# Graph-attention stage: the attention-weight tiles become the stationary operand of TensorE, head features plus a column of row weights the moving one

### What is the reference?

```python
Wh = jnp.einsum('nf,hfd->hnd', x, W)             # 8 heads, 2048 rows, 64 features
e_src = jnp.einsum('hnd,hd->hn', Wh, a1)
e_dst = jnp.einsum('hnd,hd->hn', Wh, a2)
e = jax.nn.leaky_relu(e_src[:, :, None] + e_dst[:, None, :], 0.2)
e = jnp.where(adj[None] > 0, e, -9e15)
att = jax.nn.softmax(e, axis=-1)                 # 8 x 2048 x 2048
h = jnp.einsum('hnm,hmd->hnd', att, Wh)
h = jax.nn.elu(h)
enc = jnp.transpose(h, (1, 0, 2)).reshape(x.shape[0], -1)
out = jax.nn.relu(enc @ W1.T + b1)               # then W2, W3, W4
```

### Which lines change?

The tile of attention weights becomes the stationary operand, 128 x 128 at a time, and `Wh` of the head with a 65th column is what moves: ones, which the existing scaling of `Wh` by `amp` turns into `amp`. Output rows are then graph rows, on partitions: 64 features and the row's sum beside them. Seven such 65-column results share a PSUM bank, which a matmul of zeros with one contraction row clears when a pass begins to use it. `add_up` and the way of the sums through DRAM go. VectorE inverts the sums from `raw`, ScalarE scales each 128 x 64 block (VectorE in the last pass), the ELU works on rows, and TensorE transposes the result, which ScalarE copies to `encT`. The weights ring still has three steps, but TensorE frees it and waits on it by head.

```diff
-        Wh = hold("Wh", [P, HEADS, NT, HID])
+        Wh = hold("Wh", [P, HEADS, NT, HID + 1])
...
+            nc.gpsimd.memset(Wh[:, :, :, HID:HID + 1], 1.0)
...
-    RING, DEEP = 6, 3
-    pieces = [[(lo, hi)] for _, lo, hi in passes[:LAST]] + [[(c, c + C) for c in range(passes[LAST][1], N, C)]]
-    first_piece = [sum(len(p) for p in pieces[:q]) for q in range(Q)]
-    banks = [2 * n // 4 for n in chunks]
-    first_bank = [sum(banks[:q]) for q in range(Q)]
-    sums_dram, inv_dram = ([nc.dram_tensor(f"{n}{q}_scratch", [2, hi - lo], F32).ap() for q, (_, lo, hi) in enumerate(passes)]
-                           for n in ("sums", "inv"))
+    blocks = [(hi - lo) // P for _, lo, hi in passes]
+    RING, DEEP, FIT = 5, 3, 512 // AUG
+    banks = [-(-2 * n // FIT) for n in blocks]
+    first_bank = [sum(banks[:q]) for q in range(Q + 1)]
+    first_chunk = [sum(chunks[:q]) for q in range(Q + 1)]
+    ACC_USES = first_bank[Q]
...
-        encT, low, spread = sb("encT", [P, PAIRS, N]), sb("low", [P, N]), sb("spread", [P, N])
-        sums_sb, inv_sb = sb("sums_sb", [P, 2, C]), sb("inv_sb", [P, 2 * N // P])
+        encT = sb("encT", [P, PAIRS, N])
+        raw, inv = sb("raw", [P, 2 * N // P, AUG]), sb("inv", [P, 2 * N // P])
+        enc, low = sb("enc", [P, N // P, 2, HID]), sb("low", [P, N // P, 2, HID])
         b1, b2, b3 = sb("b1", [P, 2]), sb("b2", [P, 1]), sb("b3", [P, 2])
+        zeros, zeros_set = sb("zeros", [1, FIT * AUG]), sem("zeros_set")
         acc = [scope.enter_context(nc.psum_tensor(f"e_acc{b}", [P, C], F32)) for b in range(RING)]
+        psT = scope.enter_context(nc.psum_tensor("e_psT", [P, C], F32))
...
-            def turn_sums(q):
-                n = chunks[q]
-                for b in range(banks[q]):
-                    sp.wait_ge(s_emptied, first_bank[q] + b + 1)
-                    there = (sums_dram[q][b].rearrange("(c n) -> c n", n=C) if banks[q] == 2 else
-                             sums_dram[q].rearrange("e (c n) -> (e c) n", n=C))
-                    sp.dma_start(there, sums_sb[0:P:32, b, :]).then_inc(sums_out, 16)
-                sp.wait_ge(sums_out, 16 * (first_bank[q] + banks[q]))
-                wide = 2 * n * C // P
-                flat = lambda ap: ap.rearrange("e (r w) -> (e r) w", w=wide)
-                sp.dma_start(inv_sb[:, 0:wide], flat(sums_dram[q])).then_inc(sums_in, 16)
-                sp.wait_ge(inv_done, q + 1)
-                sp.dma_start(flat(inv_dram[q]), inv_sb[:, 0:wide]).then_inc(inv_out, 16)
-                sp.wait_ge(inv_out, 16 * (q + 1))
-                if q:
-                    sp.wait_ge(scaled, first_piece[q])
-                for e in range(2):
-                    sp.dma_start(spread[e * HID:(e + 1) * HID, 0:n * C], inv_dram[q][e].partition_broadcast(HID)).then_inc(spread_in, 16)
 
...
             def empty(q):
+                units = 2 * blocks[q]
+                if q:
+                    act.wait_ge(scaled, q)
+                for b in range(banks[q]):
+                    part = slice(b * FIT, min((b + 1) * FIT, units))
+                    use = first_bank[q] + b
+                    if b + 1 < banks[q]:
+                        act.wait_ge(acc_filled, use + 1 - q)
+                    else:
+                        act.wait_ge(prob_used, 2 * NT * (q + 1))
+                    nc.scalar.copy(raw[:, part, :], acc[use % RING][:, 0:(part.stop - part.start) * AUG].rearrange("p (u d) -> p u d", d=AUG))\
+                        .then_inc(acc_emptied, 1)
+
+            def normalise(q):
+                act.wait_ge(inv_done, q + 1)
+                if q:
+                    act.wait_ge(t_filled, first_chunk[q])
+                for e in range(2):
+                    for n in range(blocks[q]):
+                        u = e * blocks[q] + n
+                        one = nc.scalar.activation(enc[:, n, e, :], raw[:, u, 0:HID], ACT.Copy, scale=inv[:, u:u + 1])
+                one.then_inc(scaled, 1)
+
+            def elu(q):
+                part = slice(0, blocks[q])
+                act.wait_ge(scaled, q + 1)
+                if q:
+                    act.wait_ge(enc_done, q)
+                nc.scalar.activation(low[:, part], enc[:, part], ACT.Relu, scale=-1.0).then_inc(neg_done, 1)
+                act.wait_ge(neg_done, q + 1)
+                nc.scalar.activation(low[:, part], low[:, part], ACT.Exp, scale=-1.0).then_inc(low_done, 1)
+
+            def turned(q, c):
                 p, lo, _ = passes[q]
-                for b in range(banks[q]):
-                    act.wait_ge(s_filled, 4 * (first_bank[q] + b + 1))
-                    if q:
-                        act.wait_ge(sums_out, 16 * first_bank[q])
-                    nc.scalar.copy(sums_sb[:, b, :], psS[(first_bank[q] + b) % 2][:, :]).then_inc(s_emptied, 1)
-                for c in range(chunks[q]):
-                    use = first_use[q] + c
-                    act.wait_ge(acc_filled, 2 * (use + 1) - q - (c + 1 == chunks[q]))
-                    if c + 1 == chunks[q]:
-                        act.wait_ge(prob_used, NT * (q + 1))
-                    nc.scalar.copy(encT[:, p, lo + c * C:lo + (c + 1) * C], acc[use % RING][:, :]).then_inc(acc_emptied, 1)
-
-            def elu(q):
-                p = passes[q][0]
-                for n, (lo, hi) in enumerate(pieces[q]):
-                    k = first_piece[q] + n
-                    act.wait_ge(scaled, k + 1)
-                    if q:
-                        act.wait_ge(enc_done, first_piece[q])
-                    nc.scalar.activation(low[:, lo:hi], encT[:, p, lo:hi], ACT.Relu, scale=-1.0).then_inc(neg_done, 1)
-                    act.wait_ge(neg_done, k + 1)
-                    nc.scalar.activation(low[:, lo:hi], low[:, lo:hi], ACT.Exp, scale=-1.0).then_inc(low_done, 1)
+                act.wait_ge(t_filled, first_chunk[q] + c + 1)
+                nc.scalar.copy(encT[:, p, lo + c * C:lo + (c + 1) * C], psT[:, :]).then_inc(t_emptied, 1)
 
...
+                if q < LAST:
+                    normalise(q)
...
+                if q < LAST:
+                    for c in range(chunks[q]):
+                        turned(q, c)
...
             def invert(q):
-                wide = 2 * chunks[q] * C // P
-                dve.wait_ge(sums_in, 16 * (q + 1))
-                nc.vector.reciprocal(inv_sb[:, 0:wide], inv_sb[:, 0:wide]).then_inc(inv_done, 1)
-
-            def normalise(q):
-                p, first, _ = passes[q]
-                dve.wait_ge(spread_in, 32 * (q + 1))
-                dve.wait_ge(acc_emptied, first_use[q] + chunks[q])
-                for lo, hi in pieces[q]:
-                    nc.vector.tensor_tensor(encT[:, p, lo:hi], encT[:, p, lo:hi], spread[:, lo - first:hi - first],
-                                            ALU.mult).then_inc(scaled, 1)
+                units = 2 * blocks[q]
+                dve.wait_ge(acc_emptied, first_bank[q + 1])
+                nc.vector.reciprocal(inv[:, 0:units], raw[:, 0:units, HID]).then_inc(inv_done, 1)
 
             def finish_elu(q):
-                p = passes[q][0]
-                for n, (lo, hi) in enumerate(pieces[q]):
-                    dve.wait_ge(low_done, first_piece[q] + n + 1)
-                    nc.vector.scalar_tensor_tensor(out=encT[:, p, lo:hi], in0=low[:, lo:hi], scalar=1.0, in1=encT[:, p, lo:hi],
-                                                   op0=ALU.subtract, op1=ALU.max).then_inc(enc_done, 1)
+                part = slice(0, blocks[q])
+                dve.wait_ge(low_done, q + 1)
+                nc.vector.scalar_tensor_tensor(out=enc[:, part], in0=low[:, part], scalar=1.0, in1=enc[:, part],
+                                               op0=ALU.subtract, op1=ALU.max).then_inc(enc_done, 1)
 
...
-                            dve.wait_ge(prob_used, n - DEEP + 1)
+                            dve.wait_ge(prob_used, 2 * (n - DEEP) + e + 1)
...
-                    if q and j == 4:
+                    if q and j == 3:
                         invert(q - 1)
                     elif q and j == 8:
-                        normalise(q - 1)
-                    elif q and j == 11:
                         finish_elu(q - 1)
             invert(LAST)
-            normalise(LAST)
+            dve.wait_ge(inv_done, LAST + 1)
+            dve.wait_ge(t_filled, first_chunk[LAST])
+            half = blocks[LAST]
+            by_block = lambda ap: ap.rearrange("p (e n) d -> p n e d", e=2)
+            nc.vector.tensor_tensor(enc[:, 0:half], by_block(raw[:, 0:2 * half, 0:HID]),
+                                    by_block(inv[:, 0:2 * half].unsqueeze(2).broadcast_to([P, 2 * half, HID])), ALU.mult).then_inc(scaled, 1)
...
-            def weigh(q, j):
-                p, lo, hi = passes[q]
-                for c in range(chunks[q]):
-                    use = first_use[q] + c
-                    if j == 0 and use >= RING:
-                        pe.wait_ge(acc_emptied, use - RING + 1)
-                    for e in range(2):
```

(92 more changed lines are left out.)

### What does the profiler show before the change?

One profiled execution on the slowest core, in us unless ns is written; L12 is line 12 of the kernel. 1 busy time (PEld: TensorE's weight loads), 2 busy tenths in 40 slices (PEclk: granted clock), 3 DMA queues, 4 the chain that ended last, 5 costly groups with the idle time before them and its releaser, 6 DMA issues. The chain is left out here.

```text
span 2814.1 us, 22878 instructions
## 1 busy us (share of the span) xinstructions
PE 2508.7 (89%) x7880; PEld 1102.7 (39%) x7880; DVE 2126.6 (76%) x2353; ACT 1523.3 (54%) x2453; POOL 383.9 (14%) x276
## 2 busy tenths in 40 slices
PE   5699989889997999989985789999999946999999
PEld 2244434444453434444442344444444422222224
DVE  3699999999956999999999566224334357999883
ACT  2899999999328999995997111111211212220212
POOL 0121112133201211332443100000000000000000
PEclk8799999999998999999997989999999978999999
DMA  3533211110002342222210241221431352011202
GB/s 112 189 112 108 69 33 37 41 39 29 25 19 82 86 131 80 62 68 68 66 34 15 63 135 60 72 78 60 135 105 62 118 203 90 1 46 46 83 9 82
DMA packets 145512, 207.88 MB, mean 74 GB/s; under 512 B 13960, under 2 KB 88584, under 8 KB 139880
## 3 DMA queue, kind: packets, MB, share of 16 engines
q1 hardware_dynamic: 145392, 206.38, 22.6%
HBM read 160.00 MB, written 46.33 MB: 73 GB/s over the span
## 5 line engine op out<-in xcount | busy, mean ns | idle before, releaser
L586 DVE SCALAR_TENSOR_TENSOR g_junk<-g_prob,g_next_trial 128x2048 uint8<-128x2048 f32 x462 | 1095.9, 2372 | 15.5
L693 ACT ACTIVATE g_junk_act<-g_prob,g_neg_trial 128x2048 uint8<-128x2048 f32 x175 | 350.2, 2001 | 3.2
L689 ACT ACTIVATE g_junk_act<-g_prob,g_neg_trial 128x2048 uint8<-128x2048 f32 x175 | 350.0, 2000 | 2.3
L1855 DVE SCALAR_TENSOR_TENSOR e_prob<-e_source,reach,edge 128x2048 f32<-128x2048 f32 (+1 forms) x160 | 298.5, 1921 | 42.1 <-PE e_acc L1886 14.4
L874 PE MATMUL g_psum<-g_B,g_late_room 128*128 128x512 f32 x512 | 245.0, 627 | 32.8 <-ACT g_late_room L631 23.4
L528 POOL TENSOR_SCALAR g_met_trial<-g_next_trial 128x4 f32<-128x4 f32 (+1 forms) x126 | 116.2, 922 | 1089.7 <-DVE g_next_trial L592 756.5
L1886 PE MATMUL e_acc<-e_prob,Wh 128*64 128x512 f32 x1024 | 231.1, 601 | 18.6 <-ACT Wh L1775 17.6
L874 PE MATMUL g_psum<-g_X,g_late_room 128*128 128x512 f32 x512 | 235.8, 608 | 9.7 <-ACT g_late_room L631 6.3
L1251 PE MATMUL t_psO<-V,t_PT 128*128 128x512 f32 x512 | 229.3, 596 | 4.7 <-ACT t_PT L1200 4.7
L529 POOL TENSOR_SCALAR g_next_trial<-g_next_trial 128x4 f32<-128x4 f32 (+1 forms) x126 | 228.4, 1813 | 9.0
L1236 PE MATMUL t_psL<-hT,qT 128*128 128x512 f32 x512 | 222.5, 592 | 3.9 <-DVE t_score L1155 2.4
(11 more groups left out here) (208 smaller groups left out, 3101.8 us busy)
## 6 DMA issues: line engine op xcount, KB each, us to landing
g_adj_T<-in_adj_t_dram SPq DMA_DIRECT2D x256, 128.0 KB, 2.3
g_late_room<-in_adj_dram SPq DMA_DIRECT2D x16, 1024.0 KB, 5.3
t_adj_rows<-in_adj_dram SPq DMA_DIRECT2D x16, 1024.0 KB, 8.2
t_adj_T<-in_adj_t_dram SPq DMA_DIRECT2D x16, 1024.0 KB, 6.1
y<-g_late_room SPq DMA_DIRECT2D x32, 256.0 KB, 3.1
g_row_in<-y SPq DMA_DIRECT2D x32, 256.0 KB, 2.8
e_source<-src SPq DMA_DIRECT2D x8, 1024.0 KB, 6.9
g_B<-in_x_dram SPq DMA_DIRECT2D x4, 1024.0 KB, 8.9
```

The source lines that it names most:

```text
L586: chain(nc.vector.scalar_tensor_tensor(out=junk[:, :], in0=row, scalar=at[:, m:m + 1], in1=row, op0=ALU.is_ge, op1=ALU.mult, accum_out=mas ...
L689: chain(nc.scalar.activation(junk_act[:, :], row, ACT.Sign, bias=neg_trial[:, :], accum_out=balance[:, :]))
L693: chain(nc.scalar.activation(junk_act[:, :], row, ACT.Relu, bias=neg_trial[:, :], accum_out=excess[:, :]))
L1855: nc.vector.scalar_tensor_tensor(out=tile_of(q, j, e), in0=source[:, p % 2, e, lo:hi], scalar=reach[:, j, h:h + 1], in1=edge[:, j, lo:hi], ...
```

### How long did it take before?

| | |
|---|---|
| time, median of 3 runs | 2822.58 us (2820.65 to 2825.95) |
| the profiled execution: own time, span | 2815.95 us, 2814.1 us |
| mean granted TensorE clock | 0.955 |
| busy share of the span: TensorE, VectorE, ScalarE, GpSimd | 89%, 76%, 54%, 14% |
| attention passes, first `weigh` matmul to first dense matmul | 2393.8 to 2741.5 us |
| 2048 x 128 tiles of weights made by VectorE (L1855) | 160 instructions, 298.5 us busy |
| `weigh` matmuls (L1886) | 1024 instructions, 231.1 us busy |
| `add_up` matmuls (L1899) | 1024 instructions, 118.5 us busy |

### What happened to the run time?

Slower: a run takes 20.4% more time than it did.

| | before | after |
|---|---|---|
| time, median | 2824.26 us | 3398.09 us (3393.76 to 3400.10) |
| ratio | | 1.2035, 95% interval 1.2011 to 1.2058 |
| profiled execution: span | 2814.1 us | 3398.0 us |
| mean granted TensorE clock | 0.955 | 0.825 |
| attention passes, to the first dense matmul | 2393.8 to 2741.5, 348 us | 2398.6 to 3321.0, 922 us |

A forecast was written before the change was run, and what follows sets the result against it. The prediction took TensorE to bound the attention passes: +149 us for weighing instructions, +15 for zeroing, +16 for transposes, -8 for the DRAM way, together +172 us, rounded down a little to 2990 us, range 2925 to 3095.

The forecast's parts named there:

- That TensorE bounds the passes, and slows them: Attention passes: TensorE 5.3 us per two-head step against VectorE's 4.8; the change's +149 us all on TensorE and the path.
- the load and not the 65 columns sets the pace: Weighing matmuls in the passes: moving 65 columns takes about 55 ns; the 128x128 load is longer and can't hide behind that.
- the route to a faster kernel: Passes: stationary loads overlap, only 65 moving columns count, VectorE bounds at about 305 us; total about 2780 us; faster: 0.07.
- That an instruction takes 118 to 120 ns, so 4096 of them cost 149 us more: Weighing matmuls in the passes: 4096 instructions take about 488 us in place of 339 us, +149 us.
- That a granted clock below 1.00 in the passes was a risk: Passes: a lower clock would act like 144 ns an instruction taken as it stands, giving near 3095 us.
- That clearing banks costs 15 us and transposes 16 us: Nearly all inside the passes: 21 zeroing matmuls about 0.75 us each, +15 us; 64 two-instruction transposes at 130 ns, +16 us.
- That the row sums' way through DRAM, which the change removes, had been nearly hidden, and that this gives back 8 us: At the change of passes: the sums' DRAM way was almost wholly hidden; its removal gives back perhaps 8 us.
- the forecast's difference of 172 us: Whole kernel: sum of the terms, +149 + 15 + 16 - 8 = +172 us.

### Why was the forecast right about the direction and wrong about the time?

The main cause of the measured 574 us: each matmul now loads a 128x128 float32 tile and moves only 65 columns, and in that stream TensorE's granted clock stays at 0.50 (1.2 GHz) for all of the passes, where it was 1.00 (2.4 GHz) before. An instruction takes 213 ns. With 130 columns over the same loads the clock is 1.00 and an instruction takes 112 ns, and the total falls from 3398 to 2971 us. A group of the kernel before that moves a single column over such loads also has 112 ns at full clock, so 65 columns would take the same (an estimate from these two). So about 427 us of the 574 us are the clock. The other 147 us or so are the loads at full clock (117 us more than all of TensorE's work in the passes before), the clearing matmuls (20 us) and the transposes (6 us).

**That TensorE bounds the passes, and slows them.** Right. TensorE is busy without a gap from 2410 us to the end of the passes, its loads for 98% of that time, and VectorE waits 589.5 us for it.

**That the load and not the 65 columns sets the pace, so the route to a faster kernel is shut.** Right. With only 9 columns moved the time was 3398.8 us, the same; with half of each tile loaded an instruction took 122 ns in place of 227 ns at the start of the passes, both at 0.50, and 62 ns at full clock.

**That an instruction takes 118 to 120 ns, so 4096 of them cost 149 us more.** This is the step that failed. The price was taken from a group that loads 128x128 and moves one column, 144 ns each at a mean clock of 0.82, scaled to full clock. For the full clock it was near: the runs show 112 ns. What failed is that the passes would have the full clock, as before; they have 0.50, an instruction takes 213 ns, and 4096 of them make 876 us in place of the forecast's 488. The mean of 0.82 was the mean of two levels: finer windows over TensorE in the kernel before (length, busy time and instructions in the window, clock, DMA share, GB/s) show the clock falling in that very group. The two rows in the second block are loads of this group and the next, which is of the same kind (start us, us).

```profile
1644.60:1647.00 2.40, 2.40 (x23) 1.00 0.94 364
1647.00:1648.00 1.00, 1.00 (x7) 0.58 0.02 6
1648.00:1649.00 1.00, 1.00 (x6) 0.50 0.00 0
...
1652.00:1653.00 1.00, 1.00 (x6) 0.50 0.00 0
1653.00:1654.00 1.00, 1.00 (x7) 0.51 0.00 0
1654.00:1655.00 1.00, 0.35 (x3) 1.00 0.00 0
```

```profile
1644.66 2.42 PEld L1053 LDWEIGHTS p_psM<-p_bq,p_wk 128*128 128x128 f32 x21 [0.24 <-issue]
...
1649.00 1.83 PEld L1056 LDWEIGHTS p_psM<-p_bk,p_bq 128*128 128x128 f32 x8
```

TensorE is busy without a gap from 1644.6 us. The last load of a row takes 0.19 us at 1.00 and 0.33 us at 0.50, so the loads start (2.42 - 0.19)/20 = 112 ns apart at first; then, with no idle time at all, the clock drops to 0.50, and they start (1.83 - 0.33)/7 = 214 ns apart. The transposes that follow from 1650.8 us, 128 moved columns to a tile, have the clock back at 1.00 by 1654 us. A warning was in the trace before the change: a stream of such loads with one column each had been seen to lose its clock. That 65 columns would lose it too, that trace didn't show.

The Trainium skill, in "TensorE: Matmul & The Clock Gate", section "What's actually happening", says that the gate follows how busy TensorE has recently been. By that rule, with busy taken as instructions running, these passes would have come to the full clock; the records have TensorE busy for all of every window at 0.50, and here the measurement decides. The same page of the Trainium skill, section "LDWEIGHTS (loading the stationary operand)", gives a load as its columns divided by 1.2 in ns, which makes an estimate of 107 ns for 128 columns. The 112 ns at full clock are near it; at 0.50 the runs show 213 ns, twice that.

**That a granted clock below 1.00 in the passes was a risk.** Named, but priced with the group's 144 ns at 3095 us. That figure mixes both levels; at the lower one an instruction takes 213 ns, and the time was 3398 us.

**That clearing banks costs 15 us and transposes 16 us.** Small in effect. The clearing took 34 us at half clock and 20 us in the run with 130 columns at full clock. A transpose was counted as two instructions and is one, so its term was twice too large: at full clock the transposes inside the passes took 6 us, at half clock 12 us.

**That the row sums' way through DRAM, which the change removes, had been nearly hidden, and that this gives back 8 us.** Nearly hidden it was: TensorE was busy 344.07 us of the 347.64 us of the passes before, so no more than 3.6 us of idle time could be given back. The saving wasn't measured alone. With 130 columns moved, when the clock is the same as before, the kernel is 149 us slower than the kernel before, near the forecast's difference of 172 us.

### What carries over to other kernels?

When a change turns long moving operands into short ones over many stationary loads, cost it at both clock levels, and look in the old trace for any group with many loads and few moved columns; read its clock in windows short enough to see whether it falls inside the group. At full clock a float32 load of 128 columns costs as much as moving about 130 columns: 112 ns an instruction with one moved column and with 130. So with 65 columns to a load about half of the time is lost even at full clock. A mean clock below 1.00 over a short group is a question, not a scale factor.

### What did the runs show of the hardware?

- A TensorE that is busy without a gap can run at 1.2 GHz for 900 us. It was so with 65 and with 9 columns moved for each 128x128 float32 load; with 130 columns for each such load the clock was 2.4 GHz, and with 65 for each 128x64 load it was so but for a dip (mean 0.96 from 2420 to 2500 us, 1.00 from 2500 to 2700 us).
- The load of a 128x128 float32 tile sets the pace of an instruction whatever it moves, up to 130 columns: 112 ns at 2.4 GHz (1 and 130 columns), 213 ns at 1.2 GHz (1, 9 and 65 columns).
- The clock changes with the stream within the launch: 0.50, 1.00, 0.50, 1.00, 0.50 over five passes of 65, 130, 65, 130 and 65 columns.
- Twice the moved columns on the bounding engine made the kernel 13% faster (3398 to 2971 us), though the added columns were of no use to the result.
- The matmuls on a row of zeros that clear a bank are slower than their columns suggest by the dense ones: 1.81 to 1.85 us for a pair of 455 columns at half clock, where 433 ns for 512 columns at full clock would give 1.54 us. Why is open.
